# Four-layer recurrent block on one core: first layer's queries and keys made among the experts' work, and Silu on ScalarE

## The diff under test

The queries and keys of the second, third and fourth batch are made as twelve units (one product into `banks[:, 6]`, one multiply on VectorE, every second one followed by an add) in the experts' stage: four ahead of the experts, then one behind each expert's first products. Their homes are `g_out` and `s_out`, which are not used until later. The first batch's group norm is also done there: centring and variance ahead of the experts, scaling behind the first pair. The passes and the experts' stage are unrolled on TensorE, VectorE and ScalarE, and the copy of the pass's input to `xb` on ScalarE goes away. The gate's Silu is one ScalarE operation in place of a sigmoid and a product. The first batch's projection in the second and fourth layer is moved ahead of the third transpose and the first logits, and a wait in the fourth layer is moved behind two steps.

```diff
             turn(0)
             turn(1)
+            project_batch_tensor(pe, run, 0)
+            turn(2)
             logits(0)
-            turn(2)
-            project_batch_tensor(pe, run, 0)
             turn(3)
...
+        def q_and_k(b):
+
+            if b == 0:
+                return qT, kT
+            home = (g_out if b < 3 else s_out)[:, :, :].rearrange("p t d -> p (t d)")
+            at = 0 if b == 1 else 2 * SEQ
+            return home[:, at:at + SEQ], home[:, at + SEQ:at + 2 * SEQ]
+
+        def unit_tensor(pe, u):
+
+            b, n = 1 + u // 4, u % 4
+            if u == 0:
+                pe.wait_ge(l0_centered, 1)
+            else:
+                pe.wait_ge(l0_rotated, u)
+            pe.matmul(banks[:, 6, :], w0[:, n, :], xnT[:, b * SEQ:(b + 1) * SEQ], start=True, stop=True).then_inc(l0_unit, 1)
+
+        def unit_vector(dve, step, u):
+            b, n = 1 + u // 4, u % 4
+            qT, kT = q_and_k(b)
+            table = C[("cosq", "sinq", "cosk", "sink")[n]]
+            to = (rot, qT, rot, kT)[n]
+            dve.wait_ge(l0_unit, u + 1)
+            dve.tensor_tensor(to[:, :], banks[:, 6, :], table, ALU.mult).then_inc(l0_rotated, 1)
+            if n % 2 == 1:
+                dve.wait_ge(l0_rotated, u + 1)
+                ready = (l0_q_ready, l0_k_ready)[n // 2]
+                dve.tensor_tensor(to, to, rot[:, :], ALU.add).then_inc(ready, 1)
+                dve.wait_ge(ready, b + 1)
+
+        def q_heads_free(eng, b):
+
+            eng.wait_ge(l0_scores, BT * b)
+            if b == 1:
+                eng.wait_ge(f0_down, 6 + 12)
...
-            with pe.Fori(1, BATCH) as b:
+            for b in range(1, BATCH):
                 pe.wait_ge(l0_s_copied, b)
                 retention_pass_tensor(pe, b, head=True, tail=True)
...
-                pe.wait_ge(l0_x_copied, b + 1)
-
-                for n in range(4):
-                    ins = pe.matmul(banks[:, n, :], w0[:, n, :], xb[:, :], start=True, stop=True)
-                ins.then_inc(l0_projected, 1)
                 if not tail:
+                    for n in range(4):
+                        ins = pe.matmul(banks[:, n, :], w0[:, n, :], xnT[:, 0:SEQ], start=True, stop=True)
+                    ins.then_inc(l0_projected, 1)
 
                     pe.wait_ge(route_slots, 1)
 
                 for t in range(BT):
-                    ins = pe.matmul(banks[:, 4 + t // 2, (t % 2) * 256:(t % 2 + 1) * 256], xb[:, t * P:(t + 1) * P],
+                    ins = pe.matmul(banks[:, 4 + t // 2, (t % 2) * 256:(t % 2 + 1) * 256], xnT[:, b * SEQ + t * P:b * SEQ + (t + 1) * P],
                                     w0vg[:, :, :], start=True, stop=True)
...
+        def centre_vector(dve, step, b):
+            dve.wait_ge(l0_y_turned, b)
+            y = banks[:, 6, :].rearrange("p (g d) -> p g d", d=D0)
+            step(dve.tensor_reduce(mean[:, 0:32], y, X, ALU.add))
+            step(dve.tensor_scalar(mean[:, 0:32], mean[:, 0:32], 1.0 / D0, None, ALU.mult))
+            dve.tensor_tensor(yc[:, :, :], y, bcast(mean[:, 0:32].unsqueeze(2), (P, 32, D0)), ALU.subtract)\
+                .then_inc(l0_centered, 1)
+
+        def variance_vector(dve, step, b):
+            dve.wait_ge(l0_squared, b)
+            step(dve.tensor_reduce(var[:, 0:32], squares[:, 0:4, :].rearrange("p t (h d) -> p (t h) d", d=D0), X, ALU.add))
+            dve.tensor_scalar(var[:, 0:32], var[:, 0:32], 1.0 / D0, EPS, ALU.mult, ALU.add).then_inc(l0_var, 1)
+
+        def scale_vector(dve, step, b):
+            dve.wait_ge(l0_rstd, b)
+            step(dve.tensor_tensor(yc[:, :, :], yc[:, :, :], bcast(rstd[:, 0:32].unsqueeze(2), (P, 32, D0)), ALU.mult))
+            y4 = yc[:, :, :].rearrange("p (t h) d -> p t h d", t=BT).rearrange("p t h d -> p t (h d)")
+            step(dve.tensor_tensor(y4, y4, bcast(gn_w[:, :].unsqueeze(1), (P, BT, D)), ALU.mult))
+            step(dve.tensor_tensor(y4, y4, bcast(gn_b[:, :].unsqueeze(1), (P, BT, D)), ALU.add))
+            dve.tensor_tensor(y4, y4, gate[:, :, :], ALU.mult).then_inc(l0_z, 1)
...
+            if tail and b > 1:
+                centre_vector(dve, step, b)
             if head:
-                dve.wait_ge(l0_projected, 2 * b + 1)
-                step(dve.tensor_tensor(rot[:, :], banks[:, 0, :], C["cosq"], ALU.mult))
-                step(dve.tensor_tensor(qT[:, :], banks[:, 1, :], C["sinq"], ALU.mult))
-                dve.tensor_tensor(qT[:, :], qT[:, :], rot[:, :], ALU.add).then_inc(l0_q_ready, 1)
-                dve.wait_ge(l0_q_ready, b + 1)
-                step(dve.tensor_tensor(rot[:, :], banks[:, 2, :], C["cosk"], ALU.mult))
-                step(dve.tensor_tensor(kT[:, :], banks[:, 3, :], C["sink"], ALU.mult))
-                dve.tensor_tensor(kT[:, :], kT[:, :], rot[:, :], ALU.add).then_inc(l0_k_ready, 1)
+                if b == 0:
+                    dve.wait_ge(l0_projected, 1)
+                    step(dve.tensor_tensor(rot[:, :], banks[:, 0, :], C["cosq"], ALU.mult))
+                    step(dve.tensor_tensor(qT[:, :], banks[:, 1, :], C["sinq"], ALU.mult))
+                    dve.tensor_tensor(qT[:, :], qT[:, :], rot[:, :], ALU.add).then_inc(l0_q_ready, 1)
+                    dve.wait_ge(l0_q_ready, 1)
+                    step(dve.tensor_tensor(rot[:, :], banks[:, 2, :], C["cosk"], ALU.mult))
+                    step(dve.tensor_tensor(kT[:, :], banks[:, 3, :], C["sink"], ALU.mult))
+                    dve.tensor_tensor(kT[:, :], kT[:, :], rot[:, :], ALU.add).then_inc(l0_k_ready, 1)
+                else:
+                    q_heads_free(dve, b)
                 for h in HEAD_SETS[1]:
                     ins = dve.tensor_scalar(q_heads[:, h, :], qT[:, :], C["heads"][:, h:h + 1], None, ALU.mult)
...
+            if tail and b > 1:
+                variance_vector(dve, step, b)
...
+                if b > 1:
+                    scale_vector(dve, step, b)
...
+        def squares_scalar(act, b):
+            act.wait_ge(l0_centered, b)
+            act.activation(squares[:, 0:4, :], yc[:, :, :].rearrange("p (t h) d -> p t (h d)", t=BT), ACT.Square)\
+                .then_inc(l0_squared, 1)
+
         def retention_pass_scalar(act, b, head, tail):
-            if tail:
-                act.wait_ge(l0_centered, b)
-                act.activation(squares[:, 0:4, :], yc[:, :, :].rearrange("p (t h) d -> p t (h d)", t=BT), ACT.Square)\
-                    .then_inc(l0_squared, 1)
+            if tail and b > 1:
...
+                if b > 0:
+                    q_heads_free(act, b)
...
+                    q_heads_free(pool, b + 1)
+                    pool.tensor_tensor(q_heads[:, heads, :], bcast(q_and_k(b + 1)[0].unsqueeze(1), (P, 2, SEQ)),
                                        bcast(C["heads"][:, heads].unsqueeze(2), (P, 2, SEQ)), ALU.mult).then_inc(l0_q_heads, 1)
-                pool.wait_ge(l0_var, b + 1)
-                pool.tensor_tensor(rstd[:, 0:32], var[:, 0:32], minus_half[:, 0:32], ALU.pow).then_inc(l0_rstd, 1)
+                if b > 0:
+                    rstds_gpsimd(pool, b)
                 for _ in range((6, 5, 5, 0)[b]):
...
-            with pe.Fori(0, 2) as i:
+            for u in range(4):
+                unit_tensor(pe, u)
+            for i in range(2):
                 for pair in range(2):
...
                             pe.matmul(banks[:, c, 0:CAP], w1_buf[:, 2 * pair + n, c * P:(c + 1) * P], x0T[:, n, :],
                                       start=True, stop=True).then_inc(f0_up, 1)
+                        unit_tensor(pe, 4 + 2 * p + n)
...
-            with act.Fori(0, 4) as i:
+            squares_scalar(act, 1)
+            for i in range(4):
...
+            centre_vector(dve, step, 1)
+            for u in range(4):
+                unit_vector(dve, step, u)
+            variance_vector(dve, step, 1)
+            for i in range(4):
                 for n in range(2):
                     for c in (1, 3):
                         dve.wait_ge(f0_up, 4 * (2 * i + n) + c + 1)
                         dve.tensor_scalar(hT0[:, n, c, :], banks[:, c, 0:CAP], 0.0, None, ALU.max).then_inc(f0_hidden, 1)
+                    unit_vector(dve, step, 4 + 2 * i + n)
...
+                if i == 0:
+                    scale_vector(dve, step, 1)
 
         def experts0_gpsimd(pool):
-            with pool.Fori(0, 4) as i:
+            rstds_gpsimd(pool, 0)
+            for i in range(4):
...
-            act.activation(xn[:, :, :], g_out[:, :, :], ACT.Sigmoid).then_inc(mix_sigmoid, 1)
+            act.activation(g_out[:, :, :], g_out[:, :, :], ACT.Silu).then_inc(mix_sigmoid, 1)
 
         def gate_silu_vector(dve, step, layer):
             dve.wait_ge(mix_sigmoid, layer + 1)
-            step(dve.tensor_tensor(g_out[:, :, :], g_out[:, :, :], xn[:, :, :], ALU.mult))
...
+                if run == 1 and st.t == 2:
+                    pe.wait_ge(route_read, 2)
...
             act.wait_ge(f3_reduced, BT * b + BT)
```

(76 more changed lines are left out.)

## The computation

```python
xn = layernorm(x)
Q, K, V = per-head products of xn           # 8 heads of 16
Q = xpos(Q); K = xpos(K, downscale=True)    # rotation
att = (Q @ K^T) * decay                     # causal
Y = att @ V
Yn = group_norm(Y) * gn_weight + gn_bias    # per head
G = xn @ W_G
s = (G * sigmoid(G) * Yn) @ W_O
g = silu(experts(xn))                       # layer 0: top 1 of 8, capacity 320
x = x + s * g                               # then layers 1, 2, 3 alike
```

## The kernel as it stood

| what | value |
|---|---|
| median of 3 runs | 969.22 us (967.23 to 971.09) |
| the profiled execution's own time | 971.23 us |
| its span in the profile | 969.5 us |
| TensorE busy | 742.0 us, 77% of the span |
| VectorE busy | 629.0 us, 65% |
| ScalarE busy | 440.1 us, 45% |
| GpSimd busy | 309.7 us, 32% |
| mean granted TensorE clock | 0.863 of full speed |
| chain that ended last | PE 56%, DVE 21%, ACT 7%, issue 5% |

### One profiled run, no edit

How to read it: one execution, slowest core, us unless ns; L and a number is a source line. 1 busy time by engine, 2 the same in 40 slices (tenths; PEclk the granted TensorE clock), 3 DMA queues, 4 the chain that set the end, 5 groups by cost and what they waited for, 6 DMA issues and landing times.

```text
span 969.5 us, 17648 instructions
## 1 busy us (share of the span) xinstructions
PE 742.0 (77%) x6120; PEld 496.4 (51%) x6121; DVE 629.0 (65%) x1090; ACT 440.1 (45%) x959; POOL 309.7 (32%) x454
## 2 busy tenths in 40 slices
PE   4759787715489999899975539986956599999984
PEld 3337554414245799755544315972654355555432
DVE  3712456796878544478765673437496978888588
ACT  3312223233127757467755152634515157777652
POOL 3422245541654010266401373257602111111011
PEclk9979989956759999899986679987666779999998
DMA  9954000001553132133150012521700932221001
GB/s 332 333 169 141 27 17 14 14 16 67 157 183 90 45 88 75 44 89 92 43 121 1 14 47 70 164 66 49 201 0 17 256 102 61 58 58 40 1 1 43
DMA packets 73464, 82.52 MB, mean 85 GB/s; under 512 B 11200, under 2 KB 57024, under 8 KB 73152
## 3 DMA queue, kind: packets, MB, share of 16 engines
q1 hardware_dynamic: 65888, 64.22, 23.0%
q0 software_dynamic: 7520, 17.58, 6.1%
HBM read 47.30 MB, written 34.08 MB: 84 GB/s over the span
## 4 chain that ended last, share of the span: by engine, by line
PE 56%; DVE 21%; ACT 7%; issue 5%; DMA 4%; SPq 4%; POOL 3%; ACTq 0%; DVEq 0%; POOLq 0%
PE banks L1412 8%; PE banks L1365 6%; PE banks L1337 4%; PE banks L1742 4%; PE banks L1749 3%; SPq L1193 3%; PE banks L903 2%; PE banks L2254 2%; PE banks L385 2%; PE banks L1883 2%; PE banks L1387 2%; PE banks L1876 2%; PE banks L2052 2%; DMA k_rows<-arena 2%; POOL rows_in L816 2%
## 5 line engine op out<-in xcount | busy, mean ns | idle before, releaser
L1525 DVE TENSOR_REDUCE arena<-banks 128x1 f32<-128x384 f32 (+3 forms) x352 | 205.8, 637 | 46.7 <-PE banks L1345 43.4
L1621 ACT ACTIVATE arena<-banks 128x512 f32<-128x512 f32 x320 | 176.8, 598 | 86.3 <-PE banks L1387 77.5
L1337 PE MATMUL banks<-arena 56*128 56x384 bf16 (+3 forms) x512 | 134.3, 327 | 24.3 <-DMA arena<-k_rows 12.1
L1365 PE MATMUL banks<-arena 56*128 56x384 bf16 (+3 forms) x512 | 121.4, 308 | 12.8 <-ACT arena L1621 5.0
L816 POOL DMA_INDIRECT rows_in<-xn,slots x80 | 84.4, 1055 | 81.7 <-DVE slots L768 43.1
L1342 PE MATMUL banks<-masks 64*128 64x128 bf16 (+2 forms) x352 | 92.5, 263 | 0.0
L1412 PE MATMUL banks<-arena 128*18 128x512 f32 (+3 forms) x1024 | 88.3, 440 | 0.0
L827 POOL DMA_INDIRECT arena<-rows_out,slots x80 | 80.1, 1001 | 23.6 <-issue 22.0
L1387 PE MATMUL banks<-masks 64*128 64x256 bf16 (+1 forms) x320 | 80.5, 252 | 0.0
L1365 PEld LDWEIGHTS banks<-arena 56*128 56x128 bf16 x512 | 41.9, 94 | 71.9 <-ACT arena L1621 52.1
L1345 PE MATMUL banks<-masks 64*128 64x64 bf16 (+2 forms) x352 | 75.3, 214 | 0.0
(11 more groups left out here) (292 smaller groups left out, 1647.3 us busy)
## 6 DMA issues: line engine op xcount, KB each, us to landing
arena<-q_rows SPq DMA_DIRECT2D x32, 224.0 KB
arena<-k_rows SPq DMA_DIRECT2D x32, 224.0 KB
rows_out<-arena POOLq DMA_DIRECT2D x22, 256.0 KB, 2.8
arena<-in_L_ffn_W SPq DMA_DIRECT2D x16, 256.0 KB, 3.2
rows_in<-zeros SPq DMA_DIRECT2D x1, 3072.0 KB, 17.5
q_rows<-arena SPq DMA_DIRECT2D x8, 384.0 KB, 5.4
k_rows<-arena SPq DMA_DIRECT2D x8, 384.0 KB, 5.7
arena<-rows_in SPq DMA_DIRECT2D x12, 256.0 KB, 3.2
```

The source lines that it names most:

```text
L1337: pe.matmul(banks[:, bank, g * length:(g + 1) * length], stack_q[rows_at, h, qt * P:(qt + 1) * P], stack_k[rows_at, h, 0:length], start=(g ...
L1365: pe.matmul(banks[:, bank, col:col + SEQ - kt * P], stack_k[rows_at, h, kt * P:(kt + 1) * P], stack_q[rows_at, h, kt * P:SEQ], start=start ...
L1525: dve.tensor_reduce(neg_max[:, st.t % 2, first:first + heads, qt], banks[:, bank, 0:heads * length].rearrange("p (g l) -> p g l", g=heads) ...
L1621: act.activation(to, scores, ACT.Exp).then_inc(at_exp, 1)
```

## Timing with the edit

Change in run time: -1.0%.

The changed kernel takes 961.31 us (median of 4 runs, 958.21 to 962.24), the kernel before 968.86 us beside it (967.23 to 971.09): a ratio of 0.9895, interval 0.9861 to 0.9928. The profiled execution took 958.21 us, its span is 956.5 us; the spans of the two profiles so differ by 13.0 us, the medians by 7.5.

A forecast was written before the change was run, and what follows sets the result against it. The first layer's passes were taken as bound by one chain across engines, not a busy engine. Gains of 28 us, less 7.4 and at most 1 for twelve added products, left about 20: 949 us, range 940 to 960.

The forecast's parts named there:

- The heads of the passes: First layer's passes: with queries and keys ready, scores start at about 144.5 instead of 149.61, 5.1 us in each of three, 15.3.
- The first group norm taken out of the second batch's pass: First of the three passes: four VectorE operations of 0.70 us leave the chain, a gain of about 2.5 us.
- fill a gap in which the weights load, and cost 1 at most: Ahead of the first layer's experts: the first four added products run while weights load, costing 1 us at most.
- The eight units among the experts' products: First layer's experts' stage: eight added products of 0.93 us in TensorE's order, where TensorE is the bound, cost 7.4 us.
- Silu in one operation: Behind the first layer's last pass, VectorE's 2.29 us product goes; as much estimated in the third layer: 4.5 us gained.
- The early projections: First batch's projection starts earlier: 3.3 us gained in the second layer, an estimated 2.5 in the fourth.
- The strongest way to the other side: Twelve products each hold TensorE for VectorE's rotation, 28 us; passes gain only 20; about 977 us. Slower by over 0.5%: 0.05.

## Review

### Why the prediction was too hopeful

949 us was forecast, in a range of 940 to 960, and 961.31 measured: faster, as forecast, but by 7.5 us (by the medians) to 10.2 us (by the ratio, 0.9895) where 20 were meant. The median lies 1.3 us outside the range; the ratio times the 969.22 us that the forecast started from gives 959.0, just inside its slow end. The main cause of the measured outcome: the rebuilt first layer wins 14.1 us in its passes (15.6 + 2.0 - 3.6, with the rounding) and pays 11.5 us for the units in the experts' stage, so most of the measured gain comes from the small edits around it. With the rebuilding alone the kernel took 969.1 us, by the ratio 1.9 us less than before (0.9980, 0.9951 to 1.0008); with the small edits alone, 965.21 us, 6.1 us less (0.9937, 0.9902 to 0.9973).

- The heads of the passes, forecast at 5.1 us for each of three passes, 15.3 in all, because queries and keys are ready: right in the sum. They gained 5.0, 5.3 and 5.3 us, 15.6 in all. In the second and third of them the scores start as forecast, right behind ScalarE's heads. In the first they don't, and there the agreement is in part luck: ScalarE's heads ended at 125.52 us, but VectorE's pair of heads waited for the experts' stores until 125.88 and then took 2.52 us beside GpSimd's heads, 0.87 in the next pass. (In the kernel before, too, the last to end ahead of the scores was VectorE's pair, from 148.69 us behind its rotations, and not ScalarE's heads.)
- The first group norm taken out of the second batch's pass, 2.5 us: 2.0.
- That the first four units "fill a gap in which the weights load, and cost 1 at most": this step failed. They cost 4.9 us, as the first expert's rows are copied at 68.19 us instead of 63.31; a second trace of the changed kernel has 66.42. All four use one bank, so the first product waits for the centring that empties it, and each later one for VectorE's multiplication of the one before; with those gaps TensorE runs at a granted clock of 0.58, a product takes 2.08 us instead of 0.86 among the experts, and the four take until 67.4. The step had priced the products at 0.93 us and had not walked through the turn-taking. With the four in banks of their own they took 3.60 us in one run, the first expert's rows were copied at 62.89 us, and the kernel took 953.58 us, ratio 0.9822 (0.9759 to 0.9884), an interval that overlaps the change's own.
- The eight units among the experts' products, 7.4 us: 6.6 (54.69 us from the first to the last copy of the experts, 48.09 before). Right, and TensorE was the bound.
- A loss that the sum lacked: behind its scores the pass of the third batch became 3.6 us longer, 20.31 us for 16.73. GpSimd makes the next batch's heads as soon as the last scores are in. In the kernel before it did so beside VectorE's rotations, which cost one of them 0.35 us (1.04 for 0.69); now it falls on VectorE's last scaling operation, 2.27 us instead of 0.69, and TensorE waits 2.94 us behind it (1.36 before); from there to the end of the pass its granted clock is 0.66 (1.00 before), and the output product takes 2.08 us for 1.16. With GpSimd's work moved behind that scaling the pass was 3.0 us shorter and the operation took 0.69 again, but the profile's span stayed at 956.5 us, as the third layer ran at a lower clock, so a gain in the whole time is not shown. The rest of the 3.6 goes with the scores' first product: 3.67 us for 2.77.
- Silu in one operation, 4.5 us in the first and third layer: 2.3 and 1.1 in the profiles. In the third layer VectorE's product of 2.21 us had hidden TensorE's transposes, 1.13 us, which now end last. A gain at the end was not forecast: 1.06 us (below).
- The early projections, 3.3 and 2.5 us: 2.0 and 3.0. In the second layer the four first products now take longer, 3.41 us for 2.71.
- The strongest way to the other side was half true: the turn-taking was named, as 2.3 us for each of twelve units. It holds for the first four (2.9 us from one product's start to the next), and not for the eight among the experts, where VectorE finishes during the products between them. Nor did GpSimd's reciprocal roots end last in the passes: in the third batch's they were done at 152.72 us, ahead of the scaling at 159.04.

Put together from the profiles: 14.1 us in the passes less 11.5 for the units is 2.6 us; Silu and projections give 2.3 + 1.1 + 1.1 + 2.0 + 3.0, without rounding 9.4. That is 12.0 of the profiles' 13.0; the rest is the third layer's higher clock (3.2 us) less 2.2 us lost, also at a lower clock, at the end of the second. Timed, the small edits alone bring 6.1 us and not 9.4, and the two timed parts, 8.0, fit the whole change (10.2 by its ratio, 7.0 to 13.5). Why the timed parts fall short of the profiles' 12.0 is not shown; the clock moves single runs by as much.

### What to carry to other kernels

Work moved into an idle engine's gap costs the length of its whole chain, not its busy time: if every product waits for another engine to empty the one bank, the gap must hold both turns, at the clock that TensorE has among such gaps (0.58 here). Follow each helper engine to its new place too, and ask which operation it will then run beside. Banks of their own for the four products, or one wait more for GpSimd, gave 5.3 us (3.5 against a second trace) and 2.95 us at their places in the traces, together about half of the 15.6 us that the passes' heads had won. Then look at the end of the span as well: in the profile the 2.95 us were gone again by there.

### What the hardware showed that was not expected

In the stretches read here GpSimd and VectorE get in one another's way only where VectorE's tensor operands all lie in SBUF. A product of 128x512 from SBUF took 2.27 us beside a GpSimd product that ran from 160.74 to 162.92 us, and 0.69 alone; it ended 0.56 us behind GpSimd's. With the GpSimd product moved to 162.13 us, VectorE's mask beside it (162.60), which reads a PSUM bank, took 1.21 us, as always, and the gate product from a bank (161.99) 0.69. The Trainium skill's page "SBUF — State Buffer", section "SBUF: two separate sides", says that VectorE and GpSimd hold a shared pair of SBUF ports as an exclusive lock for a whole instruction, for VectorE where it has two SBUF inputs (and GpSimd reads SBUF) or runs in a two-port mode. For these products the trace agrees, 2.27 us being close to the rest of GpSimd's operation (1.71) and the operation itself (0.69). For GpSimd's reciprocal roots it differs, and the measurement decides: in the kernel before, VectorE's product of two SBUF tensors took 0.29 us inside one (127.66) and 0.29 just behind it (128.31):

```profile
122.83 5.47 POOL L596 TENSOR_TENSOR rstd<-var,minus_half 128x32 f32<-128x32 f32 x1 [2.23 <-DVE var L507]
...
127.66 0.29 DVE L515 TENSOR_TENSOR arena<-arena,const 128x128 f32<-128x128 f32 x1
```

The kernel before had a pair of slowed products at its very end, on VectorE and on GpSimd:

```profile
958.89 0.68 DVE L1008 TENSOR_TENSOR s_out<-s_out,g_out 128x512 f32<-128x512 f32 x1
...
960.22 1.75 DVE L1008 TENSOR_TENSOR s_out<-s_out,g_out 128x512 f32<-128x512 f32 x1
```

```profile
959.72 1.70 POOL L2266 TENSOR_TENSOR g_out<-g_out,xn 128x512 f32<-128x512 f32 x1 [7.10 <-ACT xn L2259]
```

1.75 us for a product that takes 0.68 just before: the changed kernel leaves GpSimd's product out, and the same product takes 0.69, which is the 1.06 us gained there.

The second surprise is the spread that goes with TensorE's granted clock. The same 577 matmuls of the third layer ran at 0.82 in the kernel before and at 0.86 in the changed one (142.2 and 139.0 us). And 19 runs of the kernel before on one chip lay between 965.79 us, at a mean clock of 0.871, and 976.99 us, at 0.850. Two profiles are not enough for a change of 1%; the stretches whose instructions are equal in both tell how much of their difference the edited lines themselves did not make.
